# Node-tile transfers of 125 rows as 120 + 5, expert-row and gather tiles padded to 128 partitions

### What does this kernel compute?

```python
# x (1250, 768), src and dst (20000,), self-loops appended
x1 = relu(layernorm(x) @ W_ah + b_ah)
for W, a_s, a_d, b in layers:                 # three layers, each from x1
    h = (x1 @ W).reshape(N, 4, 192)
    e = leaky_relu((h * a_s).sum(-1)[src] + (h * a_d).sum(-1)[dst], 0.2)
    p = exp(e - segment_max(e, dst)[dst])
    xs.append(relu(segment_sum(p / segment_sum(p, dst)[dst] * h[src], dst) + b))
x2 = x + relu(concatenate(xs) @ W_out + b_out)
y = layernorm(x2)
scores, idx = top_k(y @ Wg, 2); weights = softmax(scores)
for k in range(2):                            # capacity int(1.2 * 1250 / 8) = 187 per expert
    xg = ypad[buf]                            # rows of y by expert; row 1250 is zeros
    h = einsum('ecd,edh->ech', xg, W1)
    ye = einsum('ech,ehd->ecd', h[..., :256] * silu(h[..., 256:]), W2)
    out.at[buf].add(w_buf * ye)
return x2 + out
```

### What does the change do?

Every direct transfer of a 125-row node tile (x, the residual, y, the result) becomes two: rows 0 to 119 and rows 120 to 124, both counted on the same semaphore. The expert result tiles and the gather tiles get 128 partitions: the expert-row table in DRAM holds 128 rows per tile, row numbers are computed for that spacing, and the three dummy rows are stored and gathered as well. GpSimd clears both result buffers once; VectorE presets both index tables.

```diff
+WIDE = 120
+YROWS = RT * P
-    ye_dram = nc.dram_tensor("expert_rows", (EXPERTS * ROWS, D), F32, kind="Internal").ap()
+    ye_dram = nc.dram_tensor("expert_rows", (EXPERTS * YROWS, D), F32, kind="Internal").ap()
...
-               [("x2_kept", [T, NT, D], F32), ("gg9", [T, TOPK, D], F32),
+               [("x2_kept", [T, NT, D], F32), ("gg9", [P, TOPK, D], F32),
...
-                ("XgTl", [P, KT, ROWS + 1], F32R), ("ye0", [T, D], F32), ("ye1", [T, D], F32),
-                ("Xg0", [T, D], F32), ("Xg1", [T, D], F32), ("Xg2", [T, D], F32)],
-               [(f"gg{t}", [T, TOPK, D], F32) for t in range(NT - 1)])
+                ("XgTl", [P, KT, ROWS + 1], F32R), ("ye0", [P, D], F32), ("ye1", [P, D], F32),
+                ("Xg0", [P, D], F32), ("Xg1", [P, D], F32), ("Xg2", [P, D], F32)],
+               [(f"gg{t}", [P, TOPK, D], F32) for t in range(NT - 1)])
...
-        rowI = sb("rowI", [T, NT * TOPK], I32)
-        tokI = sb("tokI", [T, EXPERTS * RT], I32)
+        rowI = sb("rowI", [P, NT * TOPK], I32)
+        tokI = sb("tokI", [P, EXPERTS * RT], I32)
...
-                sp.dma_start(X[:, t, :], x[t * T:(t + 1) * T, :]).then_inc(s_x[t], 16)
+                sp.dma_start(X[0:WIDE, t, :], x[t * T:t * T + WIDE, :]).then_inc(s_x[t], 16)
+                sp.dma_start(X[WIDE:T, t, :], x[t * T + WIDE:(t + 1) * T, :]).then_inc(s_x[t], 16)
...
+            def store_y(t):
+                r0 = t * T
+                sp.dma_start(y_dram[r0:r0 + WIDE, :], y[t % 2][0:WIDE, :]).then_inc(s_yd[t % 2], 16)
+                sp.dma_start(y_dram[r0 + WIDE:r0 + T, :], y[t % 2][WIDE:T, :]).then_inc(s_yd[t % 2], 16)
...
-                    sp.dma_start(xr[t % 2], x[t * T:(t + 1) * T, :]).then_inc(s_xr[t % 2], 16)
+                    sp.dma_start(xr[t % 2][0:WIDE, :], x[t * T:t * T + WIDE, :]).then_inc(s_xr[t % 2], 16)
+                    sp.dma_start(xr[t % 2][WIDE:T, :], x[t * T + WIDE:(t + 1) * T, :]).then_inc(s_xr[t % 2], 16)
...
-                sp.dma_start(out[t * T:(t + 1) * T, :], gg[t][:, 1, :]).then_inc(s_od[t % 3], 16)
+                sp.dma_start(out[t * T:t * T + WIDE, :], gg[t][0:WIDE, 1, :]).then_inc(s_od[t % 3], 16)
+                sp.dma_start(out[t * T + WIDE:(t + 1) * T, :], gg[t][WIDE:T, 1, :]).then_inc(s_od[t % 3], 16)
...
+            g.wait_ge(s_pj, 2 * NT)
+            for i in range(2):
+                g.memset(ye[i][:, :], 0.0).then_inc(s_yz, 1)
             g.wait_ge(s_tok, 1)
             for q in range(2):
-                g.wait_ge(s_yd[q], 16 * NT // 2)
+                g.wait_ge(s_yd[q], 32 * NT // 2)
...
-                        act.activation(ye[u % 2][:, c * HALF:(c + 1) * HALF], PS[0:T, 6 + c, 0:HALF],
+                        act.activation(ye[u % 2][0:T, c * HALF:(c + 1) * HALF], PS[0:T, 6 + c, 0:HALF],
...
-                    act.dma_start(ye_dram[u * T:(u + 1) * T, :], ye[u % 2][:, :]).then_inc(s_yed[u % 2], 16)
+                    act.dma_start(ye_dram[u * P:(u + 1) * P, :], ye[u % 2][:, :]).then_inc(s_yed[u % 2], 16)
...
-            v.tensor_scalar(tokI[:, :], PS[0:T, 1, 0:EXPERTS * RT], float(N), None, ALU.add).then_inc(s_tok, 1)
+            link(v.memset(tokI[:, :], N))
+            link(v.memset(rowI[:, :], 0))
+            v.tensor_scalar(tokI[0:T, :], PS[0:T, 1, 0:EXPERTS * RT], float(N), None, ALU.add).then_inc(s_tok, 1)
...
-            link(v.tensor_scalar(tmpk[:, :, :], rk[:, :, :], float(ROWS - 1), None, ALU.subtract))
+            link(v.scalar_tensor_tensor(out=tmpk[:, :, :], in0=rsub[:, :, :], scalar=float(P - T), in1=rk[:, :, :],
+                                        op0=ALU.mult, op1=ALU.add))
             link(v.tensor_tensor(tmpk[:, :, :], tmpk[:, :, :], keep[:, :, :], ALU.mult))
-            link(v.tensor_scalar(tmpk[:, :, :], tmpk[:, :, :], float(ROWS - 1), None, ALU.add))
-            link(v.scalar_tensor_tensor(out=rowF[:, :, :], in0=idxF[:, :, :], scalar=float(ROWS), in1=tmpk[:, :, :],
+            link(v.scalar_tensor_tensor(out=rowF[:, :, :], in0=idxF[:, :, :], scalar=float(YROWS), in1=tmpk[:, :, :],
                                         op0=ALU.mult, op1=ALU.add))
```

More of the change, by code:

```diff
@@ L288, in gnn_moe @@
             "pad_column", "rows_low_parts", "act_full", "act_high_parts", "act_low_parts"))
-        s_xt, s_xth, s_h1, s_sg, s_yb, s_yee, s_fin = (sem(n) for n in (
+        s_yz, s_xt, s_xth, s_h1, s_sg, s_yb, s_yee, s_fin = (sem(n) for n in (
+            "expert_rows_cleared",
             "rows_transposed", "rows_high_parts", "hidden_banks", "silu_ready",
@@ L430, in _ @@
                         sp.wait_ge(s_pje, 2 * (t - 1))
-                    sp.dma_start(xr[t % 2], x[t * T:(t + 1) * T, :]).then_inc(s_xr[t % 2], 16)
+                    sp.dma_start(xr[t % 2][0:WIDE, :], x[t * T:t * T + WIDE, :]).then_inc(s_xr[t % 2], 16)
+                    sp.dma_start(xr[t % 2][WIDE:T, :], x[t * T + WIDE:(t + 1) * T, :]).then_inc(s_xr[t % 2], 16)
                 if pair == PAIRS - 1 and t >= 1:
                     sp.wait_ge(s_y, t)
-                    sp.dma_start(y_dram[(t - 1) * T:t * T, :], y[(t - 1) % 2][:, :]).then_inc(s_yd[(t - 1) % 2], 16)
+                    store_y(t - 1)
             sp.wait_ge(s_zr, 1)
@@ L440, in _ @@
             sp.wait_ge(s_y, NT)
-            sp.dma_start(y_dram[(NT - 1) * T:NT * T, :], y[(NT - 1) % 2][:, :]).then_inc(s_yd[(NT - 1) % 2], 16)
+            store_y(NT - 1)
             for e in range(1, EXPERTS):
@@ L446, in _ @@
                 sp.wait_ge(s_fin, t + 1)
-                sp.dma_start(out[t * T:(t + 1) * T, :], gg[t][:, 1, :]).then_inc(s_od[t % 3], 16)
+                sp.dma_start(out[t * T:t * T + WIDE, :], gg[t][0:WIDE, 1, :]).then_inc(s_od[t % 3], 16)
+                sp.dma_start(out[t * T + WIDE:(t + 1) * T, :], gg[t][WIDE:T, 1, :]).then_inc(s_od[t % 3], 16)
             for q in range(3):
-                sp.wait_ge(s_od[q], 16 * len(range(q, NT, 3)))
+                sp.wait_ge(s_od[q], 32 * len(range(q, NT, 3)))
         @block.gpsimd
@@ L759, in row_transposes @@
                     mm = pe.transpose(PS[:, half, k * T:(k + 1) * T],
-                                      Xg[u % 3][:, (3 * half + k) * P:(3 * half + k + 1) * P], ident[0:T, 0:T])
+                                      Xg[u % 3][0:T, (3 * half + k) * P:(3 * half + k + 1) * P], ident[0:T, 0:T])
                 mm.then_inc(s_xt, 1)
@@ L820, in _ @@
                     xn_store(t - X_LAG)
-                act.wait_ge(s_x[t], 16)
+                act.wait_ge(s_x[t], 32)
                 link(act.activation(sjunk[:, :], X[:, t, :], ACT.Copy, accum_out=sumx[:, t:t + 1]))
@@ L1013, in _ @@
                         act.wait_ge(s_yb, 2 * u + c + 1)
+                        if u == 0 and c == 0:
+                            act.wait_ge(s_yz, 2)
                         if u >= 2 and c == 0:
                             act.wait_ge(s_yed[u % 2], 16 * (u // 2))
-                        act.activation(ye[u % 2][:, c * HALF:(c + 1) * HALF], PS[0:T, 6 + c, 0:HALF],
+                        act.activation(ye[u % 2][0:T, c * HALF:(c + 1) * HALF], PS[0:T, 6 + c, 0:HALF],
                                        ACT.Copy).then_inc(s_yee, 1)
@@ L1294, in rows_out @@
                 v.wait_ge(s_misc, 32)
-                v.wait_ge(s_xr[t % 2], 16 * (t // 2 + 1))
+                v.wait_ge(s_xr[t % 2], 32 * (t // 2 + 1))
                 for c in range(2):
@@ L1307, in rows_out @@
                 if t >= 2:
-                    v.wait_ge(s_yd[t % 2], 16 * (t // 2))
+                    v.wait_ge(s_yd[t % 2], 32 * (t // 2))
                     v.wait_ge(s_yt, 2 * (t - 1))
@@ L1374, in _ @@
             link(v.tensor_tensor(wk[:, :, :], wk[:, :, :], keep[:, :, :], ALU.mult))
-            link(v.tensor_scalar(tmpk[:, :, :], rk[:, :, :], float(ROWS - 1), None, ALU.subtract))
+            link(v.scalar_tensor_tensor(out=tmpk[:, :, :], in0=rsub[:, :, :], scalar=float(P - T), in1=rk[:, :, :],
+                                        op0=ALU.mult, op1=ALU.add))
             link(v.tensor_tensor(tmpk[:, :, :], tmpk[:, :, :], keep[:, :, :], ALU.mult))
-            link(v.tensor_scalar(tmpk[:, :, :], tmpk[:, :, :], float(ROWS - 1), None, ALU.add))
-            link(v.scalar_tensor_tensor(out=rowF[:, :, :], in0=idxF[:, :, :], scalar=float(ROWS), in1=tmpk[:, :, :],
+            link(v.scalar_tensor_tensor(out=rowF[:, :, :], in0=idxF[:, :, :], scalar=float(YROWS), in1=tmpk[:, :, :],
                                         op0=ALU.mult, op1=ALU.add))
-            v.tensor_copy(rowI[:, :].rearrange("p (t k) -> p t k", k=TOPK), rowF[:, :, :]).then_inc(s_tok, 1)
+            v.tensor_copy(rowI[0:T, :].rearrange("p (t k) -> p t k", k=TOPK), rowF[:, :, :]).then_inc(s_tok, 1)
             w1_low(0)
@@ L1412, in _ @@
                 v.wait_ge(s_g[t], 16 * TOPK)
-                link(v.scalar_tensor_tensor(out=gg[t][:, 0, :], in0=gg[t][:, 0, :], scalar=wk[:, t, 0:1],
+                link(v.scalar_tensor_tensor(out=gg[t][0:T, 0, :], in0=gg[t][0:T, 0, :], scalar=wk[:, t, 0:1],
```

(4 more changed lines are left out.)

### What does the profiler show before the change?

One profiled execution on the slowest core, in us unless ns is written; L12 is line 12 of the kernel. 1 busy time (PEld: TensorE's weight loads), 2 busy tenths in 40 slices (PEclk: granted clock), 3 DMA queues, 4 the chain that ended last, 5 costly groups with the idle time before them and its releaser, 6 DMA issues.

```text
span 1489.8 us, 20048 instructions
## 1 busy us (share of the span) xinstructions
PE 1307.8 (88%) x7017; PEld 1097.1 (74%) x7017; DVE 1098.4 (74%) x2456; ACT 506.9 (34%) x799; POOL 82.7 (6%) x90
## 2 busy tenths in 40 slices
PE   2799999999899979999999999999999967999900
PEld 1455666666455549999988999989999967999900
DVE  5699899999689799999998889865344464544323
ACT  6200233333111115454545554562111114554400
POOL 2300000000000000000000000000000002111041
PEclk9999999999999999999999999999999978999955
DMA  5300004021032431223231824124333327666255
GB/s 149 108 1 0 16 22 170 26 78 49 13 109 88 147 97 42 65 76 121 74 122 42 306 70 141 67 85 113 94 94 86 91 87 200 223 201 208 78 160 181
DMA packets 100008, 152.77 MB, mean 103 GB/s; under 512 B 36804, under 2 KB 66836, under 8 KB 99920
## 3 DMA queue, kind: packets, MB, share of 16 engines
q1 hardware_dynamic: 71548, 113.75, 24.8%
q10 hardware_dynamic: 18420, 20.74, 4.4%
q0 software_dynamic: 9952, 17.11, 4.1%
HBM read 111.35 MB, written 40.18 MB: 102 GB/s over the span
## 4 chain that ended last, share of the span: by engine, by line
PE 45%; DVE 19%; DMA 4%; issue 4%; POOL 2%; ACT 1%; POOLq 0%; DVEq 0%; ACTq 0%
PE PS L656 16%; PE PS L731 13%; DVE junk L1189 9%; DVE pr L1232 4%; PE PS L765 3%; PE PS L767 3%; PE PS L766 3%; DVE tt L1224 3%; POOL gg L503 2%; DMA gg<-expert_rows,rowI 1%; DMA asB<-logit_rows 1%; PE PS L759 1%; PE PS L642 1%; DMA expert_rows<-ye 1%; PE PS L603 1%
## 5 line engine op out<-in xcount | busy, mean ns | idle before, releaser
L656 PE MATMUL PS<-hs,pr 125*125 125x193 f32 x2400 | 406.6, 330 | 21.4 <-DVE pr L1232 15.3
L656 PEld LDWEIGHTS PS<-hs,pr 125*125 125x125 f32 x2400 | 394.2, 189 | 31.1 <-issue 16.1
L563 PE MATMUL PS<-W,x1T 128*125 128x384 f32 x720 | 257.1, 485 | 1.1 <-ACT hsbuf L843 0.6
L886 ACT ACTIVATE ex<-tt,as 125x1250 f32<-125x1250 f32 x120 | 158.0, 1344 | 117.7 <-DVE tt L1224 117.7
L1232 DVE SCALAR_TENSOR_TENSOR pr<-ex,CT 125x1250 f32<-125x1250 f32 x120 | 174.4, 1454 | 15.7 <-ACT ex L886 11.9
L1224 DVE SCALAR_TENSOR_TENSOR tt<-uB,as,vB 125x1250 f32<-125x1250 f32 x120 | 181.3, 1512 | 0.0
L563 PEld LDWEIGHTS PS<-W,x1T 128*125 128x125 f32 x720 | 133.2, 187 | 64.2 <-ACT hsbuf L843 1.2
L1189 DVE CUSTOM_DVE_ANT_0 junk<-asB,NEG 125x1250 bf16<-125x1250 f32 x120 | 168.3, 1453 | 12.6 <-DMA asB<-logit_rows 12.4
L580 PE MATMUL PS<-oh_dst,oh_src 128*125 128x417 f16 x600 | 131.9, 341 | 13.2 <-DVE oh_dst L1138 13.2
L580 PEld LDWEIGHTS PS<-oh_dst,oh_src 128*125 128x125 f16 x600 | 80.8, 136 | 77.5 <-issue 25.1
L539 PE MATMUL PS<-xnT,W 128*128 128x417 f32 (+1 forms) x216 | 95.9, 532 | 15.1 <-DMA W<-in_L_gnn_W_ah_dram 15.1
(11 more groups left out here) (196 smaller groups left out, 1761.3 us busy)
## 6 DMA issues: line engine op xcount, KB each, us to landing
W1s<-in_L_ffn_W_dram SPq DMA_DIRECT2D x8, 1536.0 KB, 8.5
h_rows<-hsbuf ACTq DMA_DIRECT2D x60, 187.5 KB
hs<-h_rows SPq DMA_DIRECT2D x12, 937.5 KB
emb_t<-embT SPq DMA_DIRECT2D x6, 1875.0 KB, 13.4
EBs<-emb_t SPq DMA_DIRECT2D x60, 187.5 KB, 3.9
expert_rows<-ye ACTq DMA_DIRECT2D x24, 375.0 KB
asB<-logit_rows SPq DMA_DIRECT2D x12, 625.0 KB, 5.1
uB<-uv_rows SPq DMA_DIRECT2D x12, 625.0 KB
```

Of the source, the lines that this page charges most:

```text
L563: mm = pe.matmul(PS[0:T, 6 + i % 2, 0:HALF], x1T[:, k, t * T:(t + 1) * T], W[b][:, k, c * HALF:(c + 1) * HALF], start=(k == 0), stop=(k == ...
L656: mm = pe.matmul(PS[0:T, b, r * 256:r * 256 + CP], pr[u % DEPTH][:, dt * T:(dt + 1) * T], hs[head % 2][:, st, :], start=(st == 0 and r == ...
L886: act.activation(ex[u % DEPTH][:, :], tt[u % DEPTH][:, :], ACT.Exp, bias=as2[:, u:u + 1]).then_inc(s_ex, 1)
```

### How fast was the old version?

| what | value |
|---|---|
| time, median of 3 runs | 1488.53 us |
| span of the profiled execution | 1489.8 us |
| TensorE busy | 1307.8 us (88%) |
| VectorE busy | 1098.4 us (74%) |
| ScalarE busy | 506.9 us (34%) |
| GpSimd busy | 82.7 us (6%) |
| DMA moved | 152.77 MB, mean 103 GB/s |
| load of W_ah, 2304 KB over 128 partitions, issue to landing | 24.6 us |
| load of W0, W1, W2, 2304 KB each, median issue to landing | 11.5 us |
| expert-row gathers (Xg), median issue to landing | 9.9 us |
| result gathers (gg), median issue to landing | 8.6 us |

### What was expected?

DMA was taken to end the wait at three places, TensorE and VectorE setting the pace between them; savings of 12 (start), 3 (first gather), 6 (expert stores) and 15 (tail) total 36 us, giving 1453 us, range 1438 to 1471.

### Faster or slower?

The edit saved 2.7% of the run time.

The changed kernel takes 1448.01 us (median of 4 runs, 1447.41 to 1449.88), beside 1488.68 us for the kernel before in the same rounds: 0.9731 of its time, 95% interval 0.9713 to 0.975. That is 40.7 us less.

What follows compares the result with a forecast made beforehand.

Steps and rivals of the forecast that it cites:

- Start: TensorE's first product sweep: 12 of the 15.1 us wait for W_ah, queued behind ten x loads, taken back.
- Projection: Projection stage: TensorE is nearly full there, so nothing comes back.
- First gather: First gather of 125 rows, 375 KB: from 7.22 us to about 4, so 3 us saved.
- last expert stores: Two stores at the expert stage's end, one after the other: 13.3 us together to about 7, so 6 saved.
- the two memsets "off the path": Added cost: two memsets on GpSimd, claimed to be off the path.
- Tail: Last gathers and result stores: 11.5 MB at some 280 GB/s need 41 us instead of 60; 15 us back.
- The costs: Added work across the kernel: some 30 short issues, two GpSimd memsets off the path, under 1 us of VectorE.
- The rival: x loads and result stores: spread already even, second issues cost 0.3 to 0.7 us each, 1496 us; chance of slower 0.02.

### Why was the prediction right, and where it missed?

The forecast was 1453 us with a range of 1438 to 1471, from the reading that a tile of 125 partitions is spread over few DMA engines and one of 120 or 128 over nearly all. The kernel took 1448.01 us.

**The main cause is that spread, and it is shown.** While SyncE's queue issues the loads of x, the DMA share over the 16 engines is 0.33 with 125 rows, 0.27 with 124 + 1 and 0.85 with 120 + 5, and that queue has nearly the same packets before and after (71548 and 72148 in all). With the padded tiles at 127 partitions instead of 128, nothing else changed, the kernel took 1787.26 us in its one run, and a store of expert rows cost 16.7 us instead of 2.30. With the direct transfers as 124 + 1 rows instead of 120 + 5, the same bytes in the same number of transfers, it took 1501.26 us, more than before the change. By the Trainium skill, "DMA: Bandwidth & Descriptors", section "Why a DMA increments its semaphore by 16 and not by 1", a transfer takes as many engines as the largest number up to 16 that divides the slowest dimension, which is 5 for 125, 4 for 124, 1 for 127, 15 for 120 and 16 for 128; the runs of the direct transfers and of the stores order themselves as that rule does. The shares above come to 5.3, 4.3 and 13.6 engines, near its 5, 4 and 15, other small transfers included. No profile view here names the engines of one transfer, so the exact counts are the page's.

**Start, forecast 12 us: between 9 and 12 measured, for a reason that was only half seen.** The wait behind the loads of x was read rightly: TensorE's wait for W_ah went from 15.1 to 0.8 us, and the weights were there 18.2 us earlier (27.0 instead of 45.2). Of this 10.2 us reached the end of the sweep. I had said that TensorE is busy behind the wait. In the trace it is VectorE that sets the pace there: GpSimd clears the count table for 10.5 us, VectorE's normalisation of the last x tile beside it takes 10.9 us instead of 0.68, and TensorE stands 9.1 us for it. (In the kernel before, the clearing only met the last tile but one, which took 4.37 us.) With the clearing moved ahead, the stretch fell on a cast (7.9 us instead of some 0.24), the sweep ended 2.3 us earlier, and the kernel took 1443.98 us (the intervals of this and of the 1448.01 overlap).

**Projection, forecast nothing: 2.9 us measured. This step failed.** I took TensorE as nearly full in that stage and so its transfers as harmless. The residual's 125-row loads sit in the same queue as the chunks of the embedding, and the chunks behind them come late; ScalarE waited 19.2 us for chunks between 970 and 1060 us, and 3.1 us after the change. With the residual's loads alone back in one piece the stage took 200.1 us instead of 197.1. The kernel took 1451.04 us, too near to 1448.01 to show it by itself, but the stage has 196.5 to 197.1 us in all four traces with these loads as 120 + 5 rows and 200.0 to 200.4 in all three with them whole. That gives the 3 us their cause, but not the whole of ScalarE's wait: it was 6.1 us there, and what takes away the other 13 stays open.

**First gather 3 us and last expert stores 6 us: right in place and near in size; the two memsets "off the path" were not off it.** From the first gather's issue to the first expert product it took 14.2 us before and 11.3 after, 2.9 us less. From the last expert's product stage to the first result gather it is 7.8 us less: of the two stores that stood on the chain with 5.54 and 7.72 us, one is left with 2.30. Between projection and first gather 1.3 us were lost: the last tile of y took VectorE 1.75 us instead of 0.69, beside GpSimd's new clearing of the result buffers, which runs for 1.4 us just then. Net, 9.3 us from the projection's end to the first result gather.

**Tail, from the first result gather to the end, forecast 15 us: 19.8 measured. This term was mis-sized.** I worked the bound out from 233 GB/s at a DMA share of 0.83, which gives some 280 GB/s, and put 41 us plus the last store's latency. The changed kernel reaches 308 GB/s at 0.87, and its tail, last store and all, is 40.3 us. With only the direct transfers changed (1463.96 us in all) it was 48.1 us and with only the pads (1475.29 us) 55.7, beside 60.1 before. So the gain is mostly the result stores', whose backlog lasted 17.4 us after VectorE was done when they alone were left whole, and 3.6 us in the changed kernel. I had put the whole tail down to a sum of bytes and named the last gather's landing as the place; that gather was late largely because of those stores. In the kernel with only the direct transfers changed, it lands after 11.06 us instead of 22.21 although it still has 125 rows. On the chain of the changed kernel the 19.8 us are 14.9 in that landing (7.28 us), 2.2 in GpSimd's issuing of the gathers before it, for which the forecast had nothing, and 2.6 behind VectorE's last sum.

**The costs** came out small, as forecast: ten pairs of x loads are issued in 7.2 us, where ten whole ones took 19.7 us of the queue, so the second issues cost nothing there; the memsets took about 1 us. The rival, that the spread was already even and the second issues would only add time up to 1496 us, did not happen. That the total of 36 us came so near the 40.7 is in part luck: the start gave some 2 us less than forecast, and the projection and the tail 2.9 and 4.8 us more.

### What carries over to other kernels?

Count the rows of every transfer before anything else: tile sizes that compute engines don't mind (125 of 128 partitions) can leave most DMA engines idle (a DMA share of 0.33 instead of 0.85 during the first loads here), and a pad of three rows, or a split with a first part that divides well, is cheap. Do it for background transfers too, since those behind a badly spread one on its queue come late: here the chunks of the embedding, with a median of 3.9 us to landing before the change and 2.6 after. And when a load comes earlier, look for what other engines do just then: here a clearing of 10.5 us on GpSimd took back a part of what the load had given, and moving it won only 2.3 us of that at the sweep's end, as it then held another instruction up.

### What did the runs show of the hardware?

- Row count against landing, all near 380 KB: stores of expert rows are on the chain for 2.30 us with 128 partitions, 5.5 to 7.8 with 125, 28.5 to 45.9 with 127, the last with a second store in flight: one was issued in 16.7 us on average. Indirect gathers of y's rows land after 4.6, 9.9 and 23.9 us with 128, 125 and 127 (medians).
- A queue issued more slowly where its transfers were badly spread. SyncE's queue took 19.7 us for ten 125-row loads of x, 7.2 us for twenty transfers of 120 and 5 rows, and 31.1 us for twenty of 124 and 1.
- GpSimd's own work for an indirect gather hangs on the partition count: at least 1.21 us at 125, 0.94 at 128, 2.54 at 127. Queue 0 had 9952, 3616 and 45856 packets for nearly the same bytes, as the pages of the three kernels say:

```profile
q0 software_dynamic: 9952, 17.11, 4.1%
```

```profile
q0 software_dynamic: 3616, 17.46, 3.8%
```

```profile
q0 software_dynamic: 45856, 17.66, 4.5%
```

- A VectorE instruction stood until a GpSimd memset beside it was done, in three places: the last x tile's normalisation (10.9 us for 0.68), a cast (7.9 us for 0.24), and the last tile of y beside the clearing of the two result buffers (1.75 us for 0.69; without that clearing, in the kernel with only the direct transfers changed, 0.69 again). GpSimd and then VectorE for the third, on the chain of the changed kernel:

```profile
1198.59 1.41 POOL L501 MEMSET ye<- 128x768 f32 x2
```

```profile
1198.68 1.75 DVE y L1326
```

By the Trainium skill, "SBUF — State Buffer", section "SBUF: two separate sides", the two engines share a port pair, which VectorE uses in its two-port modes for one, and the first to start holds it for its whole instruction. The traces agree in the times, with 10.52 us of memset against 10.90 us of normalisation; in which mode these instructions ran no trace shows.
